# Two layers of cross-attention and experts on one core: value products cut to 64 channels, experts' weights split in pieces

## The chip, the cores and the metric

The kernel runs on one core of one Trainium2 chip, as one launch. The metric is the time of one execution on the device in microseconds (us), as a median of several runs. TensorE (PE in the profile) multiplies matrices, VectorE (DVE), ScalarE (ACT) and GpSimd (POOL) work on tiles, and SyncE (SP) starts most transfers. Each engine runs its own list of instructions in order and waits on semaphores that the other engines raise. Tiles lie in SBUF, TensorE's results in PSUM.

## The reference

Two layers on x (16 batches, 100 tokens each, D = 512), each of cross-attention and a mixture of experts, with residual sums. The context ctx (16 x 722 x 512) is the same in both layers. All numbers are float32.

```python
x = x + attention0(layernorm(x), ctx)   # 16 heads of 64 channels
x = x + experts0(layernorm(x))          # 8 experts, each takes its 400 best tokens, hidden 2048, exact Gelu
x = x + attention1(layernorm(x), ctx)   # 16 heads of 32 channels
x = x + experts1(layernorm(x))          # each token to its best expert, 200 places each, hidden 512, Relu

# attention, per batch and head
q = (x @ Wq + bq) * scale; k = ctx @ Wk + bk; v = ctx @ Wv + bv
out = softmax(q @ k.T) @ v              # 100 x 722 probabilities; heads side by side, then @ Wo + bo

# experts, per expert e with its tokens I
y = (act(x[I] @ W1[e] + b1[e]) @ W2[e] + b2[e]) * gate; new_x[I] += y
```

## The kernel before

**Products.** Each float32 operand is split into two parts, `hi` and `lo`, kept in the format that the profile names fp32r; `hi` is a copy, `lo` is the value minus `hi`. A product runs in three passes (`three_passes`, line 68): hi x lo, lo x hi, hi x hi, summed in PSUM. So each tile that TensorE reads is first copied (mostly on ScalarE) and then subtracted (VectorE, for experts' second weights GpSimd).

**Stages.** One after another: queries of layer 0; two attention passes of layer 0 (`attention_pass` with four tiles of 128 channels each, eight heads of 64 channels, `HP` = 2 heads in a tile); output projection and routing; the experts of layer 0 (`ffn_stage_turned`); queries of layer 1; one attention pass (16 heads of 32 channels, `HP` = 4); output and routing; the experts of layer 1 (`ffn_stage`). In the text "pass" or "attention pass" counts these three calls of `attention_pass`. The first one also splits each batch's context and keeps the parts in memory (`split_here`); the other two load the parts.

**An attention pass** loops over 16 batches, and in a batch over the heads. What every engine does for one head is a *slot*, and `slots()` (before: one list for all engines) gives the order of the steps:

- `scores`: on TensorE 4 matmuls of line 640 into `sc`, after the exponent of the head before has been taken (`exp_done`), since `sc` is one buffer. VectorE then takes the maximum (line 800), ScalarE the exponent with the row sum (line 718), and VectorE scales the probabilities by the inverse of the sum (`normalise`, lines 788 and 790).
- `turn`, for the head before: six transposes of the probabilities on TensorE into `tp` (line 648), a copy on ScalarE (line 724), and on VectorE a subtraction for the low part (line 809); together they give `pt`. VectorE scales right behind this subtraction.
- `unit`: a piece of the projections of the next batch's context, placed by the table `plan`: half a tile of K (twelve matmuls of 362 columns or 360) or a chunk of 121 keys of V (twelve matmuls of 512 columns). With eight heads a slot holds two units of K, or one or two of V, in turn (2, 1, 2, 2, ...); with 16 heads each slot has about one. `evacuate` takes the unit out of PSUM: ScalarE (lines 700, 703), then VectorE (lines 772, 777). With 16 heads (`DEFER`) this is done in the next slot. SP then moves K's low part beside the high one (`move_low`).
- `split` (first pass, slots 2 to 5): a piece of the context two batches on (VectorE line 820).
- `values`: probabilities times V, once all `HP` heads of a tile of 128 channels are turned (`k % HP == 0`), so in every second slot with eight heads and in every fourth with 16. The tile has two halves of 64 channels, `g` = 0 and 1, with `GH` heads each (1 or 2), and both are done in one go: 12 matmuls with heads of 64 channels (line 672), 24 with heads of 32 (lines 674 and 675). Then ScalarE copies one part of each half (line 742), VectorE adds the low part (line 832, with heads of 64 channels) and the bias (line 839), once for each head.

TensorE's list in a slot is scores, turn of the head before, units, `values`. VectorE's is maximum, subtraction for the turn, scale, evacuations, additions of `values`. ScalarE's list goes through `reorder`, which puts a turn ahead of the scores beside it. In the last batch of a pass there are no units of a next batch, and the scores of odd heads go to free banks of `up`.

**The experts of layer 0** go over 8 experts, each in four quarters of the hidden layer (`NQD` = 4, 512 hidden channels), a quarter in four pieces of 128 (`f`, `FQ` = 4). Per `f`, TensorE makes `hp` (12 matmuls with `w1`, line 68), and then `second` of the piece before: 12 matmuls with `w2` into `yp` (line 1818). Between them `hp` is activated on ScalarE (`h_val`, line 1723), cast on VectorE (`h_hi`, line 1763), and subtracted (`h_lo`, line 1765). The weights of the next quarter are split behind `f` = 1, each as one tile of 128 x 2048: `w_high` on ScalarE (line 1703 for `w1`, line 1704 for `w2`), `w1_low` on VectorE (line 1745), `w2_low` on GpSimd (line 1663). SP loads the quarter after next when both `lo` parts are done. GpSimd also writes each expert's result into memory (`scatter`) and fetches the tokens of the next one (`gather`), in the first quarter. TensorE transposes those tokens (`turn`) after the third quarter.

**The experts of layer 1** (`ffn_stage`) have the same parts with one quarter per expert and 200 tokens (lines 1444, 1445, 1457, 1478, 1488, 1490, 1409; `gather` begins with line 1399).

## Time and profile before

| | us |
| --- | --- |
| median of 3 runs (lowest, highest) | 4359.16 (4357.05, 4361.6) |
| the profiled execution: its time | 4363.52 |
| the profiled execution: its span, first to last instruction | 4361.8 |

Busy time of the engines over the span: PE 3746.2 us (86%), DVE 2683.1 (62%), ACT 1895.0 (43%), POOL 433.0 (10%).

By stage, between two times of the span (for the attention passes without the start and without the last batch, which has no units of a next one):

| stage | from, to | us | PE | DVE | ACT | POOL | PE clock |
| --- | --- | --- | --- | --- | --- | --- | --- |
| first attention pass | 165.0, 927.8 | 762.8 | 755.83 | 534.72 | 440.62 | 10.04 | 1.00 |
| second attention pass | 991.0, 1760.8 | 769.8 | 753.73 | 495.54 | 410.22 | 0 | 0.99 |
| experts of layer 0 | 2088.0, 2735.0 | 647.0 | 600.37 | 336.19 | 219.79 | 255.65 | 0.99 |
| third attention pass | 2904.0, 3929.9 | 1025.9 | 980.05 | 770.52 | 560.32 | 0 | 1.00 |
| experts of layer 1 | 4205.0, 4362.0 | 157.0 | 112.75 | 77.69 | 46.59 | 89.11 | 0.83 |

The PE clock is what the chip granted TensorE, as a share of full speed. Busy times of engines overlap, so they don't add up to the stage. Matmuls are pipelined, each beginning before the one ahead of it ends.

### The profile page before, as it was taken

To read this page: it belongs to the slowest core of one execution; us is meant where nothing else is said; L and a number is where in the kernel's file an instruction comes from. 1 tells how busy PE (TensorE), PEld (TensorE's weight loads), DVE (VectorE), ACT (ScalarE), POOL (GpSimd) and SP (SyncE) were. 2 spreads that over 40 slices of the span, in tenths; PEclk is the share of its full clock that TensorE was granted. 3 is DMA by queue.
4 is the path that set the end of the run, shared out by engine and by line. 5 is a ranking of instruction groups with operands and counts; after the bars stand their busy time and mean duration, and the time that the engine had idled before them with its cause. 6 is when DMAs were issued, how large, how long until landed. Compare 5 with 4: busy or idle time off the path is not lost. (4 is left out here: it accounts for less than half of the span.)

```text
span 4361.8 us, 59374 instructions
## 1 busy us (share of the span) xinstructions
PE 3746.2 (86%) x22074; PEld 3399.0 (78%) x22074; DVE 2683.1 (62%) x4927; ACT 1895.0 (43%) x3542; POOL 433.0 (10%) x221
## 2 busy tenths in 40 slices
PE   5799999987999999583899899479999999996656
PEld 4689998876999999463799899468888888885445
DVE  4477777764666666447455555447777777774544
ACT  2355555543555555310333333135555555553122
POOL 0000000000000000020353353000000000000225
PEclk9899999988999999695899999689999999996768
DMA  3544444424443343321443342342222322210344
GB/s 113 200 133 157 148 135 134 134 62 143 124 118 107 107 118 97 76 71 56 149 132 127 112 139 73 89 149 69 89 91 64 94 64 91 87 42 26 99 149 112
DMA packets 272628, 466.84 MB, mean 107 GB/s; under 512 B 49220, under 2 KB 181444, under 8 KB 260076
## 3 DMA queue, kind: packets, MB, share of 16 engines
q1 hardware_dynamic: 259308, 443.43, 32.7%
q0 software_dynamic: 13056, 19.86, 2.3%
q8 instruction: 170, 2.79, 0.3%
q14 instruction: 94, 0.77, 0.1%
HBM read 290.35 MB, written 101.76 MB: 90 GB/s over the span
## 5 line engine op out<-in xcount | busy, mean ns | idle before, releaser
L724 ACT ACTIVATE a_pt<-a_tp 121x600 fp32r<-121x600 f32 x512 | 343.9, 672 | 463.3 <-PE a_tp L648 463.3
L68 PE MATMUL a_up<-a_wv_hi,a_c_lo 128*121 128x512 f32 x1152 | 476.4, 414 | 78.0 <-DVE a_wv_lo L758 78.0
L718 ACT ACTIVATE a_work<-a_sc,a_neg_max 100x722 f32<-100x722 f32 x497 | 428.9, 863 | 220.3 <-DVE a_neg_max L800 217.3
L68 PE MATMUL a_up<-a_c_hi,a_wk_lo 128*128 128x362 f32 (+1 forms) x1536 | 524.1, 341 | 0.0
L68 PE MATMUL a_up<-a_c_lo,a_wk_hi 128*128 128x362 f32 (+1 forms) x1536 | 504.2, 328 | 0.0
L68 PE MATMUL a_up<-a_c_hi,a_wk_hi 128*128 128x362 f32 (+1 forms) x1536 | 504.0, 328 | 0.0
L640 PE MATMUL a_sc<-a_kx,a_q_in 128*100 128x362 f32 x1988 | 422.2, 334 | 53.6 <-ACT a_work L718 53.6
L800 DVE TENSOR_REDUCE a_neg_max<-a_sc 100x1 f32<-100x722 f32 x497 | 449.5, 904 | 18.8 <-PE a_sc L640 13.2
L68 PE MATMUL a_up<-a_wv_lo,a_c_hi 128*121 128x512 f32 x1152 | 457.2, 397 | 0.0
L68 PE MATMUL a_up<-a_wv_hi,a_c_hi 128*121 128x512 f32 x1152 | 456.6, 396 | 0.0
L648 PE MATMUL a_tp<-ident,a_work 100*121 100x100 f32 x3072 | 424.3, 276 | 35.4 <-DVE a_work L790 35.4
L700 ACT ACTIVATE a_kx<-a_up,a_bk 128x362 fp32r<-128x362 f32 (+1 forms) x768 | 388.3, 559 | 150.4 <-PE a_up L68 150.4
L648 PEld LDWEIGHTS a_tp<-ident,a_work 100*121 100x121 f32 x3072 | 397.6, 190 | 69.7 <-DVE a_work L790 67.7
L809 DVE TENSOR_TENSOR a_pt<-a_tp,a_pt 121x600 fp32r<-121x600 f32 x512 | 400.1, 781 | 79.2 <-ACT a_pt L724 68.5
L640 PEld LDWEIGHTS a_sc<-a_kx,a_q_in 128*100 128x100 f32 x1988 | 308.2, 167 | 110.1 <-ACT a_work L718 64.7
L772 DVE SCALAR_TENSOR_TENSOR a_k_low<-a_up,a_bk,a_kx 128x362 fp32r<-128x362 f32 (+1 forms) x384 | 228.3, 595 | 244.7 <-ACT a_kx L700 225.1
L901 POOL TENSOR_TENSOR k_x<-k_x,o_bo 100x1024 f32<-100x1024 f32 x16 | 42.5, 2695 | 2954.9 <-DMA k_x<-in_x 1674.2
L790 DVE TENSOR_SCALAR a_work<-a_work,a_row_inv 100x722 f32<-100x722 f32 x512 | 306.1, 598 | 17.9
L777 DVE TENSOR_TENSOR a_v<-a_up,a_v 121x512 fp32r<-121x512 f32 x288 | 198.4, 689 | 182.9 <-ACT a_v L703 182.7
L68 PEld LDWEIGHTS a_up<-a_wv_hi,a_c_lo 128*121 128x121 f32 x1152 | 212.7, 185 | 124.1 <-issue 78.9
L1763 DVE CAST f_h_hi<-f_h_val 128x400 fp32r<-128x400 f32 x128 | 147.7, 1154 | 250.2 <-ACT f_h_val L1723 250.2
L68 PEld LDWEIGHTS a_up<-a_c_lo,a_wk_hi 128*128 128x128 f32 x1536 | 290.7, 189 | 0.6
(279 smaller groups left out, 7291.0 us busy)
## 6 DMA issues: line engine op xcount, KB each, us to landing
f_w_raw<-in_L_w SPq DMA_DIRECT2D x80, 1024.0 KB
a_c_hi<-ctx_parts SPq DMA_DIRECT2D x32, 1452.0 KB, 6.5
a_c_lo<-ctx_parts SPq DMA_DIRECT2D x32, 1452.0 KB, 10.9
a_q_in<-queries SPq DMA_DIRECT2D x512, 50.0 KB, 2.2
a_c_raw<-in_ctx_t SPq DMA_DIRECT2D x16, 1452.0 KB, 6.6
ctx_parts<-a_c_hi SPq DMA_DIRECT2D x16, 1452.0 KB, 4.9
ctx_parts<-a_c_lo SPq DMA_DIRECT2D x16, 1452.0 KB, 8.9
a_kx<-a_k_low SPq DMA_DIRECT2D x256, 90.5 KB, 2.2
```

The source lines that it names most:

```text
L68: last = nc.tensor.matmul(out, w, m, start=(first and n == 0), stop=(final and n == len(todo) - 1))
L640: last_mm = nc.tensor.matmul(scores_at(k, last)[0:NQ, half, 0:KA], q_in[:, k, part], kx[:, 2 * t + k % 2, keys], start=(part == 1), stop=( ...
L648: mm = nc.tensor.transpose(tp[0:KR, j // 3, (j % 3) * NQ:(j % 3 + 1) * NQ], probs[:, s[2] % 2, j * KR:(j + 1) * KR], ident[0:NQ, 0:NQ])
L700: ins = nc.scalar.activation(kx[:, 2 * t + odd, lo:lo + n], up[bank_of[u]][:, 0:n], ACT.Identity, bias=bk[:, t:t + 1])
L718: nc.scalar.activation(probs[:, k % 2, 0:NK].rearrange("p (a n) -> p a n", a=2), scores_at(k, last)[0:NQ, :, 0:KH], ACT.Exp, bias=neg_max[ ...
L724: nc.scalar.activation(pt_part(s[2], 0), tp[0:KR, :, 0:3 * NQ].rearrange("p a (j q) -> p a j q", j=3), ACT.Copy).then_inc(t_hi, 1)
L772: ins = nc.vector.scalar_tensor_tensor(out=k_low[:, half, 0:n], in0=up[bank_of[u]][:, 0:n], scalar=bk[:, t:t + 1], in1=f32(kx[:, 2 * t, lo ...
L777: ins = nc.vector.tensor_tensor(v[:, vp, t, :, 1:3], v_block(u), f32(v[:, vp, t, :, 0::3]), ALU.subtract)
L790: nc.vector.tensor_scalar(probs[:, k % 2, 0:NK], probs[:, k % 2, 0:NK], row_inv[:, k % 2:k % 2 + 1], None, ALU.mult).then_inc(p_done, 1)
L800: nc.vector.tensor_reduce(neg_max[:, k % 2:k % 2 + 1], scores_at(k, last)[0:NQ, :, 0:KH], mybir.AxisListType.XY, ALU.max, negate=True).the ...
L809: nc.vector.tensor_tensor(pt_part(s[2], 1), tp[0:KR, :, 0:3 * NQ].rearrange("p a (j q) -> p a j q", j=3), f32(pt_part(s[2], 0)), ALU.subtr ...
L1763: nc.vector.tensor_copy(h_hi[:, f % 2], h_val[:, f % 2]).then_inc(h_hi_d, 1)
```

## The change

In the attention passes the value product is cut from a tile of 128 channels to a *group* of 64 (`GH` heads: one with 64 channels, two with 32). A batch has `NG` = `NH // GH` = 8 groups in every pass. A group's product runs in the slot two heads behind its last head: in every slot with heads of 64 channels, in every second with heads of 32. The single order of steps becomes one order per engine, written out in `slot`; `reorder` goes. On TensorE a slot is now scores, a first piece of the units (`ahead`, cut at `AHEAD` columns), `values`, turn of the head before, the other units. On VectorE it is maximum, evacuations and the `ahead` units' own, scale (`scaled`), additions of `values`, subtraction for the turn, the other evacuations, split; in the last batch the subtraction stands right behind the maximum. SP's list has the stores of `values` last.

In both expert stages `w_high`, `w1_low` and `w2_low` take a quarter of a tile (128 x 512) in place of the whole: a piece behind each `f` on ScalarE and VectorE, four in a row on GpSimd. The cast of `h_hi` on VectorE goes; ScalarE runs the activation of `hp` a second time with `h_hi` as its output. The semaphores count pieces; TensorE waits for all four of a quarter, as before for the whole, and SP loads behind the last piece.

```diff
+        NG = NH // GH
+        AHEAD = 3 * KA + 1
-        def slots(b, par, last):
...
-            for k in range(NH):
-                yield ("scores", k)
-                if k > 0:
-                    yield ("turn", b, k - 1)
...
-                if k % HP == 0 and (k > 0 or not first):
-                    yield ("values", b if k else b - 1, (k // HP - 1) % TT)
+        def cut(parts):
+            ahead, behind, cost = [], [], 0
+            for u, begin, end in parts:
+                for c in range(begin, end):
+                    half = ahead if cost < AHEAD else behind
+                    cost += 3 * (KA if u[0] == "k" else TW)
...
+            return ahead, behind
+        def slot(b, par, last, k, engine):
...
+            ahead, behind = cut([part for part in plan[k] if not (last and part[0][3])])
+            ahead, behind = list(with_evacuation(b, par, ahead)), list(with_evacuation(b, par, behind))
...
+            g = (k - 1) // GH - 1
+            if (g >= 0 or not first) and (k - 1) % GH == 0:
+                values = [("values", b, g) if g >= 0 else ("values", b - 1, g + NG)]
...
+            if engine == "pe":
+                return scores + ahead + values + turn + behind
+            if engine == "sp":
+                return scores + evacuated + ahead + behind + split + values
+            if engine == "act":
+                if last:
+                    return turn + scores + evacuated + ahead + behind + values
+                return evacuated + scores + ahead + values + turn + behind + split
+            if last:
+                return scores + turn + scaled + evacuated + ahead + behind + values
+            return scores + evacuated + ahead + scaled + values + turn + behind + split
...
             if last:
                 yield ("turn", b, NH - 1)
-                yield ("values", b, TT - 1)
+                for g in range(NG - 2 if GH == 1 else NG - 1, NG):
+                    yield ("values", b, g)
...
# TensorE, values
-                            pe.wait_ge(t_lo, head(vb, (t + 1) * HP - 1) + 1)
+                            pe.wait_ge(t_lo, head(vb, (g + 1) * GH - 1) + 1)
...
# VectorE
-                            if waiting is not None:
-                                normalise(b, waiting)
+                        elif s[0] == "scale":
+                            normalise(b, s[1])
...
# experts (both stages alike)
                 def w2_low(n, par):
-                    pool.wait_ge(w2_hi_d, n + 1)
-                    nc.gpsimd.tensor_tensor(w2_lo[:, par], w2_raw[:, par], f32(w2_hi[:, par]), ALU.subtract).then_inc(w2_lo_d, 1)
+                    for c in range(FQ):
+                        pool.wait_ge(w2_hi_d, n * FQ + c + 1)
+                        nc.gpsimd.tensor_tensor(w2_lo[:, par, c], w2_raw[:, par, c], f32(w2_hi[:, par, c]),
+                                                ALU.subtract).then_inc(w2_lo_d, 1)
...
                             nc.scalar.activation(h_val[:, f % 2], hp[f % 2][:], act_func,
                                                  bias=b1[:, bass.ds(m, 1)]).then_inc(h_val_d, 1)
-                            if f == 1 and (q < NQD - 1 or ahead(ep, last)):
-                                w_high((u + 1) % 2, i * NQD + (u + 1) // 2 + 1)
+                            nc.scalar.activation(h_hi[:, f % 2], hp[f % 2][:], act_func,
+                                                 bias=b1[:, bass.ds(m, 1)]).then_inc(h_hi_d, 1)
+                            if q < NQD - 1 or ahead(ep, last):
+                                w_high((u + 1) % 2, i * NQD + (u + 1) // 2 + 1, f)
...
                             dve.wait_ge(h_val_d, m + 1)
-                            nc.vector.tensor_copy(h_hi[:, f % 2], h_val[:, f % 2]).then_inc(h_hi_d, 1)
                             dve.wait_ge(h_hi_d, m + 1)
...
-                            if f == 1 and (q < NQD - 1 or ahead(ep, last)):
-                                w1_low(e * NQD + q + 1, (ep * NQD + q + 1) % 2)
+                            if q < NQD - 1 or ahead(ep, last):
+                                w1_low(e * NQD + q + 1, (ep * NQD + q + 1) % 2, f)
...
-                        pe.wait_ge(w1_lo_d, e * NQD + q + 1)
+                        pe.wait_ge(w1_lo_d, (e * NQD + q + 1) * FQ)
```

## Rows read from the trace of the kernel before

**Rows 1.** Waits of TensorE, third pass (line, for what: us in total, times, longest).

```profile
PE a_sc L640 <- ACT a_work L718: 45.9, 60, 0.8
```

**Rows 2.** Waits of TensorE, first pass.

```profile
PE a_sc L640 <- ACT a_work L718: 7.0, 14, 0.5
```

**Rows 3.** Waits of TensorE, experts of layer 0.

```profile
PE f_yp L1818 <- DVE f_h_lo L1765: 29.6, 25, 1.5
```

**Rows 4.** Timeline, third pass (start, duration, instruction, [idle before and what ended it]).

```profile
...
3315.31 0.25 PE L674 MATMUL a_pv<-a_pt,a_v 121*128 121x200 f32 x1
...
3317.97 0.83 PE L640 MATMUL a_sc<-a_kx,a_q_in 128*100 128x362 f32 x4
...
3318.64 0.78 PE L648 MATMUL a_tp<-ident,a_work 100*121 100x100 f32 x6
3318.89 1.32 DVE L839 SCALAR_TENSOR_TENSOR a_o_t<-a_pv,a_bv,a_pv_rest 32x100 f32<-32x100 f32 x4 [2.46 <-ACT a_pv_rest L742]
...
3319.20 0.41 PE L68 MATMUL a_up<-a_c_hi,a_wk_lo 128*128 128x360 f32 x1
...
3320.24 0.91 DVE L800 TENSOR_REDUCE a_neg_max<-a_sc 100x1 f32<-100x722 f32 x1
...
3321.09 0.33 PE L68 MATMUL a_up<-a_c_hi,a_wk_hi 128*128 128x360 f32 x1
3321.18 0.78 DVE L809 TENSOR_TENSOR a_pt<-a_tp,a_pt 121x600 fp32r<-121x600 f32 x1
...
3322.20 0.91 PE L640 MATMUL a_sc<-a_kx,a_q_in 128*100 128x362 f32 x4 [0.77 <-ACT a_work L718]
3322.37 0.60 DVE L790 TENSOR_SCALAR a_work<-a_work,a_row_inv 100x722 f32<-100x722 f32 x1
...
```

**Rows 5.** Groups of instructions, whole span (busy us, mean ns | idle before, releasers).

```profile
...
L772 DVE SCALAR_TENSOR_TENSOR a_k_low<-a_up,a_bk,a_kx 128x362 fp32r<-128x362 f32 (+1 forms) x384 | 228.3, 595 | 244.7 <-ACT a_kx L700 225.1 <-DMA a_kx<-a_k_low 2.9
...
L777 DVE TENSOR_TENSOR a_v<-a_up,a_v 121x512 fp32r<-121x512 f32 x288 | 198.4, 689 | 182.9 <-ACT a_v L703 182.7
...
L820 DVE TENSOR_TENSOR a_c_lo<-a_c_raw,a_c_hi 128x726 fp32r<-128x726 f32 x56 | 51.2, 914 | 3.0
...
```

**Rows 6.** Timeline of TensorE, last batch of the second pass.

```profile
1780.24 2.88 PE L672 MATMUL a_pv<-a_pt,a_v 121*128 121x200 f32 x12 [1.58 <-DVE a_pt L809]
...
1787.76 1.54 PE L648 MATMUL a_tp<-ident,a_work 100*121 100x100 f32 x6 [2.26 <-DVE a_work L790]
1790.88 2.88 PE L672 MATMUL a_pv<-a_pt,a_v 121*128 121x200 f32 x12 [1.58 <-DVE a_pt L809]
...
```

**Rows 7.** Timeline, experts of layer 0, around one wait for the hidden layer.

```profile
...
2296.94 4.90 POOL L1663 TENSOR_TENSOR f_w_lo<-f_w_raw,f_w_hi 128x2048 fp32r<-128x2048 f32 x1 [10.16 <-ACT f_w_hi L1704]
...
2297.66 4.41 DVE L1763 CAST f_h_hi<-f_h_val 128x400 fp32r<-128x400 f32 x1 [0.28 <-ACT f_h_val L1723]
...
2301.38 0.59 ACT L1723 ACTIVATE f_h_val<-f_hp,f_b 128x400 f32<-128x400 f32 x1 [3.75 <-PE f_hp L68]
...
2302.73 0.45 PE L1818 MATMUL f_yp<-f_h_hi,f_w_lo 128*128 128x400 f32 x1 [1.48 <-DVE f_h_lo L1765]
...
```

**Rows 8.** Busy times by window, experts of layer 0: us, PE, PEld, DVE, ACT, POOL, clock.

```profile
2088.00:2735.00 647.00, 600.37 (x3312) 584.28 (x3312) 336.19 (x348) 219.79 (x251) 255.65 (x104) 0.99 0.37 116
```

**Rows 9.** One tile, the raw weights: duration ns least/median/longest, first and last start.

```profile
L1630 SPq DMA_DIRECT2D f_w_raw<-in_L_w x32: 367/373/507, 2069.6 to 2669.7; - x32
...
L1703 ACT ACTIVATE f_w_hi<-f_w_raw x32: 1900/1905/1912, 2080.9 to 2699.1; 128x2048 fp32r<-128x2048 f32 x32
...
L1745 DVE TENSOR_TENSOR f_w_lo<-f_w_raw,f_w_hi x32: 2283/2293/6730, 2082.9 to 2701.0; 128x2048 fp32r<-128x2048 f32 x32
...
```

**Rows 10.** Timeline of GpSimd, experts of layer 0, around one scatter and gather.

```profile
2258.46 6.78 POOL L1663 TENSOR_TENSOR f_w_lo<-f_w_raw,f_w_hi 128x2048 fp32r<-128x2048 f32 x1 [14.29 <-ACT f_w_hi L1704]
...
2282.17 4.61 POOL L1663 TENSOR_TENSOR f_w_lo<-f_w_raw,f_w_hi 128x2048 fp32r<-128x2048 f32 x1
...
```

**Rows 11.** Groups of instructions, experts of layer 1 (busy us, mean ns | idle before).

```profile
...
L1399 POOL COPY f_rows_from<-slot_rows 100x2 uint32 (+1 forms) x7 | 11.4, 1623 | 0.0
```

More of the change, by code:

```diff
@@ new lines, in group @@
+        def group(b, g):
+            return b * NG + g
+        def cut(parts):
[4 more added lines that the diff above has]
+                    cost += 3 * (KA if u[0] == "k" else TW)
+                    if half and half[-1][0] == u:
+                        half[-1] = (u, half[-1][1], c + 1)
+                    else:
+                        half.append((u, c, c + 1))
+            return ahead, behind
@@ L443, in slots @@
+        def slots(b, par, last, engine):
+            for k in range(NH):
+                yield from slot(b, par, last, k, engine)
             if last:
                 yield ("turn", b, NH - 1)
-                yield ("values", b, TT - 1)
+                for g in range(NG - 2 if GH == 1 else NG - 1, NG):
+                    yield ("values", b, g)
         def rows_of(j):
@@ L467, in scores_at @@
             return up_all[:, 0:2] if last and k % 2 and k >= first_odd else sc
-        def reorder(steps):
-            out = []
-            for s in steps:
-                if s[0] == "turn" and out and out[-1][0] == "scores" and s[2] != out[-1][1]:
-                    out.insert(len(out) - 1, s)
-                else:
-                    out.append(s)
-            return out
         def batches(program):
@@ L548, in program @@
                         keep_parts(1, 1)
-                    for s in slots(b, par, last):
+                    for s in slots(b, par, last, "sp"):
                         if s[0] == "scores" and s[1] == 2 and more and not split_here:
@@ L622, in program @@
                     par_of[0] = par
-                    for s in slots(b, par, last):
+                    for s in slots(b, par, last, "pe"):
                         if s[0] == "scores":
@@ L710, in program @@
                 def program(b, par, last, half_b):
-                    steps = list(slots(b, par, last))
-                    for s in reorder(steps):
+                    for s in slots(b, par, last, "act"):
                         if s[0] == "scores":
@@ L833, in program @@
[L833 to L841 removed]
+                            _, vb, g = s
@@ L842, in program @@
+                            for j in range(GH):
+                                rows = slice(at * HALF + j * HD, at * HALF + (j + 1) * HD)
+                                ins = nc.vector.scalar_tensor_tensor(
+                                    out=o_t[rows, op, t, :], in0=pv[rows, (2 * at + j) * NQ:(2 * at + j + 1) * NQ],
+                                    scalar=bv[rows, t:t + 1], in1=pv_rest[rows, j * NQ:(j + 1) * NQ],
+                                    op0=ALU.add, op1=ALU.add)
                             ins.then_inc(o_done, 1)
@@ L1711, in y_bias @@
                                              bias=b2[:, bass.ds(e * DC + c, 1)]).then_inc(y_biased, 1)
-                w_high(0, 1)
+                for c in range(FQ):
+                    w_high(0, 1, c)
                 x_high(0, 0)
@@ L1753, in y_gate @@
                                                 None, ALU.mult).then_inc(y_ready, 1)
-                w1_low(0, 0)
+                for c in range(FQ):
+                    w1_low(0, 0, c)
                 x_low(0, 0)
```

175 lines of the change are left out of this document (80 added, 95 removed).

## The prediction

> **What bounds the kernel now.** I read the page first (TensorE busy 86% of the span), then the busy times by stage (the table above), then in each stage the waits of TensorE, and last the order of time around the longest of them. Where TensorE never waits, a faster engine beside it brings nothing, so the waits are what a new order can give back. In the third attention pass TensorE waits 60 times, 45.9 us in all, always for the exponent of the head before [rows 1]; in the first pass 14 times, 7.0 us [rows 2]; in the second the same view has no such row. In the first expert stage it waits 25 times, 29.6 us, for `h_lo` [rows 3].
>
> Why the third pass waits is seen in [rows 4]. In a slot that holds `values`, the product (24 matmuls, from 3315.31) ends where the next scores start, at 3317.97. Then VectorE has four bias additions, 1.32 us, from 3318.89, and they stand in its queue ahead of the maximum of those scores, which starts at 3320.24 although the scores were written by 3318.80. The exponent waits for that maximum. The scores behind the exponent could have started at 3321.26 (one step behind the matmul of 3321.09) and start at 3322.20: 0.94 us lost, and their block lasts 0.83 in place of 0.67 (3317.97 to 3318.64), so 1.1 us for an idle time of 0.77: 60 x 1.1 = 66 us. From the same rows, at full rate: scores 0.67, transposes 0.56, a K unit of twelve matmuls 2.06, `values` 2.66.
>
> **Term 1, third pass.** Nothing is removed: all matmuls, copies and additions remain. Moved: `values` is cut to one group (twelve matmuls, 1.33 us; two additions, 0.66) in every second slot, behind a first piece of the unit; the transposes follow it; VectorE now scales the probabilities before it adds and before it subtracts for the transposes. What is queued behind a wait: on TensorE a late `values` holds up the transposes and the rest of the unit; on VectorE the scale waits for the exponent with all of its slot behind it. I follow a slot from the start of its scores. Even slot (0.67 + 1.03 + 0.56 + 1.03 = 3.29 us): maximum 0.86 to 1.77; 1.05 later (3321.15 to 3322.20) the next scores may start, at 2.82, 0.47 to spare; scale done 1.82 behind the maximum (3321.15 to 3322.97), at 3.59; subtraction 0.78, done at 4.40, which is 1.11 into the next slot. Odd slot (4.62): maximum 1.14 to 2.05, next scores allowed at 3.10; scale done at 3.87; additions to 4.53; subtraction to 5.34, 0.72 into the next. The group's product needs the subtraction of the even slot, 1.11 into its own: it comes up at 0.67 + 1.03 = 1.70 behind a piece of a K unit, at about 1.37 behind a V chunk. So 0.26 to 0.59 to spare, and no wait in any slot. The units' evacuations on VectorE (0.60 and 0.69 [rows 5]) lie in the 1.05 for which it waits. I take the whole 66 us; bounds 35 (half of it stays) and 70.
>
> **Term 2, first and second pass.** Here a group is one head (six matmuls, 0.67 us) in every slot. VectorE's slot is now maximum 0.91, wait 1.05, scale 0.77, the group's additions about 0.6, subtraction 0.78, evacuations; the subtraction no longer fills the wait for the exponent, as it did at 3321.18 [rows 4]. With [rows 5] that is 5.3 us against 5.9 of TensorE in a slot with two K units, 4.8 against 4.7 with one V unit, 5.5 against 7.5 with two. In the second pass the excess of the short slot is taken back by the next one; the subtraction is done about 1.3 into a slot whose product comes up at 1.70: no wait before, none after, 0 us. The first pass has in slots 2 to 5 also the split of a later batch (0.91 each [rows 5]): VectorE's lag grows to about 3.3 us at slot 6, whose product then waits, 0.3 by this count, up to 0.9 with the roundings against it. In return go 14 waits of 0.50 idle, 0.8 lost each [rows 2]. I take 0; bounds -12 and +14.
>
> **Term 3, last batch of each pass.** Few units are left, and the chain is serial. In [rows 6] transposes last 1.54, copy and subtraction follow, and twelve `values` matmuls, 2.88, run only behind the subtraction of the head just transposed; from one such block to the next, two heads, 10.64 us. Afterwards a head's cycle is transposes, copy and subtraction (1787.76 to 1790.88, 3.12) and six matmuls, 1.44, which also cover the scale: 2 x 4.56 = 9.1. Three pairs of heads, and half a product less at the end: -6 in each of the first two passes; in the third, where the final product goes from 24 matmuls to twelve, I take -3. Sum -15; bounds -30 and 0.
>
> **Term 4, first expert stage.** Removed: the cast of `h_val` on VectorE. [Rows 7] show its cost: a cast lasts 4.41 us, until the subtraction of `w2` on GpSimd (4.90) ends, and TensorE waits 1.48. On average 29.6/25 = 1.18, with 0.3 to start again as in [rows 4] about 1.5: 25 x 1.5 = 37 us. Added: the activation a second time on ScalarE, 0.59. Moved: a quarter of the weights' split behind each f. That puts a new wait on the path: the last quarter of `w1_lo` is made behind f = 3, and TensorE needs it after only one more product. From the start of `h_val`: two activations of 0.5 to 0.6 and 0.63 (a quarter of 1.91 [rows 9] is 0.48, the rest a fixed part, both estimates) to `w1_hi`, during which VectorE makes `h_lo`; then 0.69 (a quarter of 2.29 is 0.57): about 2.5. TensorE began the product 0.3 earlier (0.16 of overlap between blocks in [rows 4], and a handover) and is free at 12 x 0.181 - 0.3 = 1.9 (600.37 us over 3312 matmuls [rows 8]). So 0.6 lost, 0.7 with the start, at two quarter borders an expert (the third is covered by the transposes of the next expert's tokens, the fourth by one more product): 17 x 0.7 = 12. Net -25; bounds -37 and 0.
>
> The port is the point to weigh. In [rows 9] `w1_lo` has 2.29 as median and 6.73 as longest, and GpSimd's subtraction, mostly 4.6 to 4.9, can last 6.78 [rows 10]: of two subtractions between SBUF tiles the one that begins second waits. The Trainium skill, "SBUF — State Buffer", section "SBUF: two separate sides", says that VectorE instructions with two SBUF inputs and GpSimd instructions that read SBUF exclude each other for a whole instruction; that would include `h_lo`, which no row here shows beside GpSimd's. By that rule the new pieces meet at every f. By rows: a piece on GpSimd is about 1.2 (4.61/4), and `h_lo` has two products, 4.4, for a chain of 2, so this is no term; where it may bite is rival C. The loads are issued later too, behind the last piece; the first 2 MB took 11.3 us from issue to use (2069.6 to 2080.9 [rows 9]), and the shortest time left is about 14.
>
> **Term 5, second expert stage.** It runs from gather to transposes to scatter, and GpSimd's copy of the row numbers ahead of each gather has a mean of 1.62 us [rows 11], held up by `w1_lo` of 2.29, of which a piece of 0.69 remains: (1.62 - 0.69) x 7 = 6.5. I take -7; bounds -15 and +3.
>
> **Sum.** -66 + 0 - 15 - 25 - 7 = -113. The profiled execution took 4363.5 us, the median of the runs 4359.2, 4.4 less: 4250.5 profiled, **4246 us** as a median. About 0.2% (9 us) is what a measurement of this kernel tells from no change.
>
> **Rivals.** (B) The third pass keeps waits: handovers eat the 0.47 or the 0.26, and half of term 1 goes, or all of it and term 3: 4285 to 4330. For it: margins of a few tenths; against: durations repeat to 0.01 us (1900 to 1912 ns [rows 9]). (C) The pieces bring nothing to the experts: the borders cost more, and in quarter 2 GpSimd is late. From scatter to the end of the gathers it takes 16.9 us (2265.24 to 2282.17 [rows 10]), begins that some 4 us later than before, and then has four pieces, 4.8, for a product due 6.5 into the quarter; with `h_lo` and `w1_lo` holding the port 1.3, it is on the edge, 7 us for each us that it is late. Terms 4 and 5 zero: 4278. (D) Slower: VectorE's new order makes each product wait for its subtraction. The passes have 384 groups; with a margin of about 0.3, all 113 us are used up when the subtraction comes 0.6 us later than I count in each of them; 0.75 later gives 4420. Against it: the handovers in [rows 4] are 0.03 (3321.15 to 3321.18). (F) More: the borders covered and the last batches shorter: 4195 to 4210.
>
> **How the numbers follow.** Forecast (4210 to 4285) 0.60, B 0.15, C 0.10, F 0.05, nothing measurable 0.03, D 0.07. Faster 0.90, same 0.03, slower 0.07. The range 4210 to 4315 leaves out F, D, no change and the upper part of B: 0.19.
>
> **What would show it.** Third pass: no wait of scores for the exponent; two slots in 7.9 us. First pass: waits moved from scores to `values`, in slot 6. Experts: no wait for `h_lo`, but 17 of about 0.6 before `f_hp` for `w1_lo`. The prediction is wrong if `values` waits for the subtraction in many slots, or if a border costs over 2 us.

## The result and the profile after

The changed kernel takes **4286.1 us** as a median of four runs (4283.5 to 4291.6), the kernel before 4360.2: a ratio of 0.9833, interval 0.9816 to 0.9850, 74 us less. The forecast was 4246 us, 113 less, with a range of 4210 to 4315. The two traces, placed stage beside stage, give (us):

| part | forecast | measured | from, to |
| --- | --- | --- | --- |
| term 1: third pass, first to last full batch | -66 | -68.2 | 1029.7, 961.5 |
| term 2: first and second pass, the same | 0 | -8.4 | 737.5 + 727.5, 733.7 + 723.0 |
| term 3: last batch of the three passes | -15 | -2.7 | 49.7 + 49.4 + 92.0, 52.1 + 50.8 + 85.6 |
| term 4: experts of layer 0 | -25 | **+8.2** | 637.6, 645.8 |
| term 5: experts of layer 1 | -7 | -10.8 | 154.3, 143.5 |
| the rest, whose code is the same | 0 | +6.7 | spans 4361.8, 4286.6 |

A pass is measured from its first maximum on VectorE to that of its last batch; a last batch from there to the last bias addition; the experts of layer 0 from their first to their last matmul of `hp`, those of layer 1 from their first to the end of the span. The rest is what the differences of the rows above (-81.9) leave of the spans' difference (-75.2).

A single trace places such a row to a few us only. The experts of layer 0 took 635 to 638 us in the four traces with the old code for them, and 642 to 646 in four with the new; a last batch of the first two passes took 49.3 to 53.8 in the seven traces with the changed kernel's code for it. So term 4 is a loss in all of them, and the gain of 6 us for each of the first two passes' last batches is in none; the exact sizes differ.

The page of the changed kernel gives the busy time by engine. VectorE has 174 us less: the casts, 171 us, are gone, `h_lo` and `w1_lo` take 70 us more, and for the rest its instructions overlap more in the record. ScalarE has 102 us more; its second activation is 89 us, the split in pieces 49 more than before.

```profile
span 4286.6 us, 60489 instructions
...
PE 3723.5 (87%) x22074; PEld 3420.5 (80%) x22074; DVE 2509.1 (59%) x4887; ACT 1996.8 (47%) x3942; POOL 418.8 (10%) x341
```

Busy times by window (from and to, us, then PE, PEld for TensorE's weight loads, DVE, ACT, POOL, clock), for the three passes without their last batch and the experts of layer 0:

```profile
165.00:924.00 759.00, 754.34 (x4550) 689.40 (x4549) 516.78 (x986) 435.52 (x878) 10.05 (x8) 1.00 0.45 144
989.70:1755.40 765.70, 749.22 (x4548) 691.68 (x4549) 471.26 (x933) 403.47 (x822) 0.00 (x0) 0.99 0.40 115
2911.60:3872.70 961.10, 960.54 (x6338) 903.28 (x6337) 754.34 (x1406) 584.08 (x1168) 0.00 (x0) 1.00 0.28 83
2085.00:2732.00 647.00, 601.17 (x3275) 587.62 (x3276) 210.82 (x308) 295.73 (x560) 238.98 (x195) 0.97 0.37 116
```

The third pass is now busy on TensorE for 960.5 of 961.1 us. The waits of TensorE (us in total, times, longest) that answer to [rows 1 to 3], in the third pass, in the first, and in the experts of layer 0 (there the first two rows of the list):

```profile
PE a_sc L659 <- ACT a_work L734: 0.6, 1, 0.6
```

```profile
PE a_up L68 <- DVE a_wv_lo L774: 25.3, 1, 25.3
PE a_pv L690 <- DVE a_pt L821: 4.7, 14, 0.3
```

```profile
PE f_hp L68 <- DVE f_w_lo L1763: 29.9, 17, 5.0
PE f_xp L1816 <- DVE f_xe_lo L1758: 6.0, 7, 0.9
```

Of the 60 waits for the exponent one is left. In the first pass the 14 waits moved from the scores to `values`, all in slot 6. The experts wait no more for `h_lo`, but 17 times for `w1_lo`: the number of the forecast, with 29.9 us in place of 12. Of these, 26.7 are six waits of 4.1 to 5.0 us, all at one border, behind the second quarter, in six of the eight experts. The timeline at one of them:

```profile
2195.08 1.01 POOL L1669 DMA_INDIRECT f_xg<-table,f_rows_from  x1 [0.30 <-issue]
...
2196.11 4.96 POOL L1677 TENSOR_TENSOR f_w_lo<-f_w_raw,f_w_hi 128x512 fp32r<-128x512 f32 x4
...
2197.06 4.45 DVE L1784 TENSOR_TENSOR f_h_lo<-f_h_val,f_h_hi 128x400 fp32r<-128x400 f32 x1 [3.17 <-ACT f_h_hi L1741]
...
2201.43 0.68 DVE L1763 TENSOR_TENSOR f_w_lo<-f_w_raw,f_w_hi 128x512 fp32r<-128x512 f32 x1
...
2202.16 0.70 PE L68 MATMUL f_hp<-f_xe_hi,f_w_lo 128*128 128x400 f32 x1 [4.13 <-DVE f_w_lo L1763]
...
```

Read it from the top: GpSimd ends its gather late and then does four pieces of `w2_lo` one behind the other, 4.96 us. VectorE's `h_lo` begins inside that and ends 0.4 us behind the last of the four: 4.45 us in place of 0.57 alone. The last piece of `w1_lo` stands behind it, and TensorE waits 4.13 us for that. No row of TensorE's list waits for `w2_lo`. The row of the matmul shows a second cost: it takes 0.70 us in place of 0.34, since behind this pause the granted clock is 0.50, its level of 1.2 GHz (before it 1.00, 2.4 GHz). The first `f` behind the six pauses is 1.6 to 2.8 us longer than the same `f` elsewhere (4.45). The clock by window, behind the pause and ahead of it (third column from the end):

```profile
2202.00:2206.00 4.00, 3.84 (x12) 3.80 (x13) 0.11 (x1) 0.00 (x0) 0.00 (x0) 0.50 0.69 210
2180.00:2195.00 15.00, 14.74 (x82) 14.68 (x82) 3.86 (x7) 6.38 (x13) 11.22 (x10) 1.00 0.85 216
```

### The profile page after: what moved, and what is told of

Same layout as the page of the kernel before. It is cut to its first block and busy times, and to the rows that moved or that the text cites. A ratio compares the mean times of both kernels' runs of the same rounds, so it can differ in the third digit from the quotient of the medians.

```text
span 4286.6 us, 60489 instructions
## 1 busy us (share of the span) xinstructions
PE 3723.5 (87%) x22074; PEld 3420.5 (80%) x22074; DVE 2509.1 (59%) x4887; ACT 1996.8 (47%) x3942; POOL 418.8 (10%) x341
## 5 line engine op out<-in xcount | busy, mean ns | idle before, releaser
L659 PEld LDWEIGHTS a_sc<-a_kx,a_q_in 128*100 128x100 f32 x1988 | 329.3, 168 | 35.7 <-issue 4.4
L1784 DVE TENSOR_TENSOR f_h_lo<-f_h_val,f_h_hi 128x400 fp32r<-128x400 f32 x128 | 98.7, 771 | 416.9 <-ACT f_h_hi L1741 416.9
L804 DVE RECIPROCAL a_row_inv<-a_row_sum 100x1 f32<-100x1 f32 x512 | 84.0, 164 | 374.2 <-ACT a_work L734 372.1
L68 PEld LDWEIGHTS a_up<-a_c_hi,a_wk_lo 128*128 128x128 f32 x1536 | 290.8, 189 | 0.9
```

Of the source, the lines that this page charges most:

```text
L68: last = nc.tensor.matmul(out, w, m, start=(first and n == 0), stop=(final and n == len(todo) - 1))
L659: last_mm = nc.tensor.matmul(scores_at(k, last)[0:NQ, half, 0:KA], q_in[:, k, part], kx[:, 2 * t + k % 2, keys], start=(part == 1), stop=( ...
L804: nc.vector.reciprocal(row_inv[:, k % 2:k % 2 + 1], row_sum[:, k % 2:k % 2 + 1]).then_inc(inv_done, 1)
L1784: nc.vector.tensor_tensor(h_lo[:, f % 2], h_val[:, f % 2], f32(h_hi[:, f % 2]), ALU.subtract).then_inc(h_lo_d, 1)
```

## Experiments

**The two halves alone.** The attention of the changed kernel with the experts of before, and the reverse (whole functions exchanged).

> The attention passes of the changed kernel with the experts of the kernel before. By the traces of the two kernels the third pass alone gave 73 us (15 steady batches, about 4.7 us each, and the last batch), the first two about 7 us between their first and their last batch, of which the last products behind them take some 5 back, and the experts of layer 0 took 8 and those of layer 1 gave 11. If these add up, this kernel takes about 4288 us, and its experts of layer 0 wait for h_lo as before. The rival is that the parts lean on each other (a stage that begins at another clock or with loads less far ahead): then it is off by more than 6 us from 4288.

> The experts of the changed kernel with the attention of the kernel before. If the stages add up: about 4357 us (+8 in the experts of layer 0, -11 in those of layer 1), which is no change that a measurement can tell. In the experts of layer 0 each quarter border but one waits about 0.5 us for w1_lo, and the border behind the second quarter about 4 us in six of the eight experts. The rival (C as forecast, the experts' parts bring nothing because the borders all cost more): every border would wait over 1 us.

Measured: attention alone **4279.6** us (ratio 0.9815, 0.9799 to 0.9831), experts alone **4361.1** (1.000, 0.999 to 1.001). So the attention brings 81 us and the experts' part nothing, as rival C's price for terms 4 and 5 had it. With the experts alone the border behind the second quarter waits as in the whole change (29.9 us in 17 waits); the rival of that run, that every border costs over 1 us, falls. The run with the attention alone is 8 us faster than the sum said, more than the 6 allowed. In its trace (of the fastest of its four runs, 4274.4 us) the last batches of the three passes are 1.5 to 2.7 us shorter than in the changed kernel, and the stretch from the second pass to the experts 3.6, though their code is the same. Why they vary is not shown for that stretch; for the last batches see below. So a term of a few us is read from its own stage.

**GpSimd's burst.** Two kernels that keep all work and change only the time at which GpSimd does its part. In the first the gather goes behind the pieces of the second quarter; in the second the pieces of that quarter go behind VectorE's.

```diff
# gather_later, experts of layer 0, GpSimd
-                        if q == 0 and ahead(ep, last):
+                        if q == 1 and ahead(ep, last):
                             gather(e + 1, 1 - ep)
# pool_after_vector, w2_low in quarter 1 only
+                    if behind_vector:
+                        pool.wait_ge(w1_lo_d, (n + 1) * FQ)
                     for c in range(FQ):
```

> The changed kernel with the gather of the next expert's tokens moved from the first quarter to behind the four pieces of w2_lo in the second. Nothing is removed. Theory P: the border behind the second quarter waits because GpSimd, late from scatter and gather, subtracts four pieces in one go (4.96 us), and VectorE's h_lo beside it lasts 4.45 us in place of 0.57; with the gather later GpSimd is not late, no four pieces stand in a row, and six borders lose 6.2 us each: the stage is about 37 us shorter, 4249 us in all. Rival Q: the border is long since the pieces lengthen the chain from h_val to w1_lo on ScalarE and VectorE, or since weights arrive late; then nothing changes (4286).

> The changed kernel with one wait more: in the second quarter GpSimd begins its four pieces only when VectorE has done its own four. GpSimd is then even later, its work the same. Theory P (VectorE stands still while GpSimd subtracts): the wait of 4 us for w1_lo at that border falls to about 0.5, the burst meets the h_lo of the next quarter's first piece instead and costs 1 to 3 us there, some 2 to 4 us less for an expert, 4262 to 4275 us. Rival C as forecast (GpSimd's lateness itself, through w2_lo): GpSimd ends 2 us later, so the stage is 10 to 15 us longer, about 4300.

Measured: **4252.3** us (ratio 0.9752) and **4249.7** us (0.9743). A typical expert takes 76.2 us in both, 82.9 in the changed kernel, 79.2 before. The second run is the one that decides: GpSimd ends later than in the changed kernel, and 36 us are gone, so its lateness as such costs nothing; what cost was VectorE beside it. The run gave more than expected: the `h_lo` that met the burst took 0.60 us, and only the `w1_lo` of the next piece was long (1.78), for which TensorE did not wait:

```profile
2197.27 7.08 POOL L1679 TENSOR_TENSOR f_w_lo<-f_w_raw,f_w_hi 128x512 fp32r<-128x512 f32 x5 [2.23 <-DVE f_w_lo L1765]
...
2200.90 0.60 DVE L1786 TENSOR_TENSOR f_h_lo<-f_h_val,f_h_hi 128x400 fp32r<-128x400 f32 x1 [3.72 <-ACT f_h_hi L1743]
...
2201.42 1.78 DVE L1765 TENSOR_TENSOR f_w_lo<-f_w_raw,f_w_hi 128x512 fp32r<-128x512 f32 x1
```

TensorE's wait for `w1_lo` in this kernel, and the durations of `h_lo` (in ns: least, median, longest):

```profile
PE f_hp L68 <- DVE f_w_lo L1765: 5.2, 17, 0.4
```

```profile
L1786 DVE TENSOR_TENSOR f_h_lo<-f_h_val,f_h_hi x128: 566/576/764, 2091.0 to 2697.2; 128x400 fp32r<-128x400 f32 x128
```

There are still 17 waits, now 5.2 us, 0.3 each: the plain borders of the forecast, which had about 0.6 for each.

**`w2_lo` on VectorE.**

```diff
                     nc.vector.tensor_tensor(w1_lo[:, par, c], ...).then_inc(w1_lo_d, 1)
+                    dve.wait_ge(w2_hi_d, n * FQ + c + 1)
+                    nc.vector.tensor_tensor(w2_lo[:, par, c], w2_raw[:, par, c], f32(w2_hi[:, par, c]),
+                                            ALU.subtract).then_inc(w2_lo_d, 1)
```

> The changed kernel with the pieces of w2_lo in the experts of layer 0 on VectorE, each behind its piece of w1_lo; GpSimd only scatters and gathers. VectorE gets 124 subtractions of about 0.69 us more, 85 us, in a stage where it is busy a third of the time. Theory P (VectorE stood still beside GpSimd's subtractions): no subtraction of VectorE in the steady part of this stage is over 1 us, all borders are alike at about 0.5, and the kernel takes 4246 to 4252 us, as with the gather moved. Rival: VectorE's longer list delays h_lo or w1_lo, and the borders cost more than 1 us: 4265 or more.

Measured: **4247.8** us (0.9741). All subtractions of VectorE in the steady part of the stage last the same now, and 85 us more work on it cost nothing (least, median, longest in ns; `w1_lo`, `w2_lo`, `h_lo`):

```profile
L1754 DVE TENSOR_TENSOR f_w_lo<-f_w_raw,f_w_hi x124: 679/684/687, 2095.0 to 2681.1; 128x512 fp32r<-128x512 f32 x124
L1757 DVE TENSOR_TENSOR f_w_lo<-f_w_raw,f_w_hi x124: 680/685/689, 2095.6 to 2681.7; 128x512 fp32r<-128x512 f32 x124
```

```profile
L1778 DVE TENSOR_TENSOR f_h_lo<-f_h_val,f_h_hi x126: 566/576/577, 2094.5 to 2689.9; 128x400 fp32r<-128x400 f32 x126
```

**The plain borders.** In the kernel with the gather moved, the pieces are placed two behind `f` = 0 and one each behind 1 and 2, on ScalarE and VectorE alike (VectorE's lines are shown).

```diff
+        pieces = [[0, 1], [2], [3], []]
...
-                                w1_low(e * NQD + q + 1, (ep * NQD + q + 1) % 2, f)
+                                for c in pieces[f]:
+                                    w1_low(e * NQD + q + 1, (ep * NQD + q + 1) % 2, c)
```

> The kernel with the gather moved, and the pieces placed earlier in a quarter: two behind f = 0, one each behind f = 1 and 2, none behind f = 3. Theory: the border waits because the last piece of w1_lo is made behind f = 3; now it is there a whole f earlier, the 17 waits for w1_lo go, and each border gives back 0.5 us: 8 to 11 us less than with the gather moved alone, about 4243 us. Rival: what waits there is h_lo's own chain or the loads; then no change against 4252.

Measured: **4242.6** us (0.9731), 9.7 less than with the gather moved alone; a typical expert takes 75.1. TensorE's list of waits in this stage has no row for `w1_lo` any more. The theory stands: what a plain border cost came from the place of the last piece.

**The last batch.** The order of ScalarE and VectorE in it, nothing else:

```diff
# ScalarE
-                    return turn + scores + evacuated + ahead + behind + values
+                    return values + turn + scores + evacuated + ahead + behind
# VectorE
-                return scores + turn + scaled + evacuated + ahead + behind + values
+                return scores + values + turn + scaled + evacuated + ahead + behind
```

> The changed kernel with another order in the last batch of each pass alone: ScalarE copies the rest of values ahead of the turn's copy and the exponent, VectorE adds it behind the maximum and ahead of the subtraction. Theory: a head takes 6.0 us there since each product waits for the bias addition of the product before, and that stands behind the exponent on ScalarE and behind subtraction and scale on VectorE; with the new order the chain is the one that was forecast, 4.4 to 4.7 us for a head, 8 to 9 us less in each of the first two passes and 3 to 8 in the third: 4262 to 4268 us in all. Rival: the low clock of TensorE there sets the cycle (scores, product and transposes one behind the other); then it stays near 6 us and the kernel at 4286.

Measured: **4258.9** us (0.9765), 27 less than the changed kernel: 15.0 and 13.5 in the last batches of the first two passes (52.1 to 37.1, 50.8 to 37.3), nothing in the third (85.6, 85.5). So the mechanism was right, the size too small, and the third pass's part wrong; why that pass gains nothing was not tried. First the changed kernel, its timeline in the last batch of the second pass:

```profile
1789.82 1.42 PE L667 MATMUL a_tp<-ident,a_work 100*121 100x100 f32 x6
...
1791.28 0.67 ACT L740 ACTIVATE a_pt<-a_tp 121x600 fp32r<-121x600 f32 x1 [4.04 <-PE a_tp L667]
1791.84 0.86 ACT L734 ACTIVATE a_work<-a_up,a_neg_max 100x722 f32<-100x722 f32 x1
...
1792.81 0.25 ACT L758 ACTIVATE a_pv_rest<-a_pv 64x100 f32<-64x100 f32 x1
...
1793.95 0.33 DVE L845 SCALAR_TENSOR_TENSOR a_o_t<-a_pv,a_bv,a_pv_rest 64x100 f32<-64x100 f32 x1
...
1794.42 1.57 PE L690 MATMUL a_pv<-a_pt,a_v 121*128 121x200 f32 x6 [1.98 <-DVE a_o_t L845]
1795.79 1.42 PE L667 MATMUL a_tp<-ident,a_work 100*121 100x100 f32 x6
...
```

The product of 1794.42 waits for the bias addition of the product before it, since both use the buffer `pv`; that addition waits for the copy at 1792.81, which stands in ScalarE's list behind the turn's copy and the exponent; and the turn stands behind the product. From transposes to transposes it is 5.97 us. Then the kernel with the new order:

```profile
1765.55 0.92 PE L690 MATMUL a_pv<-a_pt,a_v 121*128 121x200 f32 x6 [0.91 <-DVE a_pt L821]
...
1766.41 0.88 PE L667 MATMUL a_tp<-ident,a_work 100*121 100x100 f32 x6
1766.51 0.25 ACT L758 ACTIVATE a_pv_rest<-a_pv 64x100 f32<-64x100 f32 x1 [0.98 <-PE a_pv L690]
...
1768.03 0.78 DVE L821 TENSOR_TENSOR a_pt<-a_tp,a_pt 121x600 fp32r<-121x600 f32 x1 [0.34 <-ACT a_pt L740]
...
1768.86 0.92 PE L690 MATMUL a_pv<-a_pt,a_v 121*128 121x200 f32 x6 [0.91 <-DVE a_pt L821]
...
```

It takes 3.31 us for a head, not 4.4 to 4.7. The rest is the clock: the product's six matmuls take 0.92 and not 1.57, the transposes 0.88 and not 1.42. Busy times by window, the changed kernel's last batch and this one's (clock in the third column from the end):

```profile
1762.00:1808.00 46.00, 29.35 (x149) 26.12 (x148) 24.14 (x50) 16.68 (x37) 0.00 (x0) 0.68 0.05 13
```

```profile
1748.00:1779.00 31.00, 22.00 (x149) 18.91 (x148) 24.62 (x50) 16.15 (x37) 0.00 (x0) 1.00 0.07 19
```

These are 149 matmuls each time, at 0.68 and at 1.00. The low clock was an effect of the waits and not their cause, and went with them; so the rival falls as well. The changed kernel's own trace tells the two costs apart, since its clock stayed at 1.00 for the first heads of this batch:

```profile
1773.57 0.79 PE L667 MATMUL a_tp<-ident,a_work 100*121 100x100 f32 x6
...
1777.39 0.89 PE L690 MATMUL a_pv<-a_pt,a_v 121*128 121x200 f32 x6 [2.37 <-DVE a_o_t L845]
1778.12 1.32 PE L667 MATMUL a_tp<-ident,a_work 100*121 100x100 f32 x6
```

```profile
1766.00:1778.00 12.00, 5.65 (x41) 5.05 (x42) 7.79 (x16) 4.56 (x11) 0.00 (x0) 1.00 0.18 48
```

At full clock the changed kernel takes 4.55 us for this head, the new order 3.31; at the lower level the changed kernel takes 5.8 to 6.0. So the wait costs about 1.3 us for a head, and the clock as much again. That fits the few us by which last batches of the same code differ: in other traces the clock comes back to 1.00 for a few us, or falls at another head.

**Why the third pass waited.** Three kernels take the attention's change apart: additions held back in the kernel before; the same with half of them in each of the next two slots; and the changed kernel with VectorE's subtraction of the turn ahead of the scale again, as in the old order.

```diff
# adds_later: the kernel before, VectorE; additions() is the old code of the step
+                            while held:
+                                additions(*held.pop())      # behind the next slot's subtraction and scale
                         elif s[0] == "values":
-                            ... (the additions)
+                            held.append((s[1], s[2], half_b))
# adds_spread: the same, with half of the additions
+                            held.extend((s[1], s[2], half_b, part) for part in range(2))
# cut_only: the changed kernel, VectorE
-            return scores + evacuated + ahead + scaled + values + turn + behind + split
+            return scores + evacuated + ahead + values + turn + scaled + behind + split
```

> The kernel before with one move alone: VectorE's additions of values are held back until the maximum, the subtraction and the scale of the next slot are done. The product stays in one go for 128 channels, its place on TensorE stays, the experts stay. Theory: all that the third pass lost was that four additions stand ahead of the next maximum; a steady batch goes from 68.9 us to 64.2 to 64.5, as with the whole change, TensorE waits there for no exponent, and the kernel takes about 4292 us. Rival: the gain needs the product cut in two (2.66 us in one go are too long for a slot); then a batch stays above 66.5 and the kernel above 4325.

> The kernel before with the additions held back as in the run that only moved them, but half of them in each of the next two slots. The product stays in one go for 128 channels. Theory (what stalls the third pass is the sum of VectorE's work between two maxima against TensorE's slot: 0.91, 0.78, 0.84, 0.60 and the additions against 3.3 us): two additions in a slot still overfill it, 3.8 against 3.3, by half of what four did: TensorE's waits fall from 39 us to 10 to 25, a batch to 65.5 to 67.5, the kernel to 4290 to 4320. Rival A: spreading is enough, 64.2 to 64.5 and about 4270. Rival B: nothing but the cut helps, a batch stays at 68.6, 4333.

> The changed kernel with VectorE's old order in a slot: subtraction of the turn, then scale (and the additions ahead of both), so that of the attention's change the cut and TensorE's order remain. Counted as in the forecast, the scale is done some 1.3 us into the next slot, and the next maximum can start only then, 0.5 later than the scores allow: that uses up all that there was to spare. Theory (the cut and the new order are both needed in the third pass): scores wait again in the shorter slots, a steady batch takes 65 to 67 us in place of 64.2, the kernel 4298 to 4330. Rival (the cut alone does it): 64.2 to 64.5 and 4286 to 4291.

Measured, with a steady batch of the third pass in us (68.9 before, 64.2 after): additions held back **4333.1** (0.9937, 0.9920 to 0.9953), 68.6; spread **4395.6** (1.0079, 1.0063 to 1.0094), 68 to 73; cut only **4303.7** (0.9862, 0.9845 to 0.9878; four runs from 4296.7 to 4312.8), 66.1. TensorE's waits in the steady part of the third pass, in that order:

```profile
PE a_sc L640 <- ACT a_work L718: 39.9, 59, 0.7
```

```profile
PE a_sc L640 <- ACT a_work L718: 22.6, 65, 0.9
PE a_up L68 <- DVE a_k_low L772: 14.3, 13, 1.9
```

```profile
PE a_tp L667 <- DVE a_work L806: 12.8, 59, 0.2
```

My theory for the first of them fell. The additions went out of the maximum's way, and one slot later the next maximum came late all the same: four additions, 1.32 us, do not fit into a short slot, 3.3 us, beside the maximum (0.91), the subtraction (0.78), the scale (0.76) and a unit (0.60). By slot (maximum to maximum) the batch of before has 7.27, 3.35, 3.34, 3.18; with the additions held back 5.85, 4.73, 3.33, 3.12: the long time moved on by one slot. The gain of this kernel, 28 us, is mostly elsewhere, above all in the first pass: 48.3 us a batch, against 49.4 before and 49.1 with the change. Spread over two slots, the waits for the exponent nearly halve, as expected (22.6 us), but the kernel is slower: a batch's last additions are now a slot later, SP's store waits for them (it starts 13.3 us into the batch, 7.3 in the kernel before), and the moves of K's low part stand behind that store in SP's list. VectorE's evacuation of K then waits for such a move 13 times, 29.2 us, and TensorE for that evacuation 14.3, about once a batch:

```profile
DVE a_k_low L772 <- DMA a_kx<-a_k_low: 29.2, 13, 3.1
```

That wait was in none of the three accounts, so this run says nothing of the time that spreading alone gives. The cut, with TensorE's new order, keeps 2.8 of the 4.7 us of a batch; what waits there is not the scores, as was written, but the transposes, for the scale, 0.2 each. So moving the additions without the cut brings 0.3 us a batch, the cut without VectorE's new order 2.8, and the two together 4.7; VectorE's whole new order without the cut was not tried. In the first pass VectorE's new order costs: its full batches take 733.7 us with it, and 727.8 with the old one.

**The version that the runs point to.** It has the last batch's order, `w2_lo` on VectorE in both expert stages and the pieces early; a second kernel is the same with the splits of the first pass moved.

```diff
-            if split_here and 2 <= k < 2 + DC and b + 2 < NB:
-                split = [("split", b + 2, par, k - 2)]
+            if split_here and b + 2 < NB:
+                split = [("split", b + 2, par, c) for c in {2: [0], 3: [1, 2], 6: [3]}.get(k, [])]
```

> The version that the runs point to: the changed kernel with the last batch's order, w2_lo on VectorE in both expert stages, and the pieces of layer 0 early in their quarter. If the gains add up: 27 + 38 + 9 us less than the changed kernel, and in layer 1's experts some 4 to 8 (waits of 7.9 us for an h_lo that stood beside GpSimd): 4202 to 4212 us.

> The same with one more move: in the first pass the context's split goes from slots 2, 3, 4, 5 to 2, 3 (two pieces) and 6, so that slot 5, the one with least room on VectorE, has none. Theory (the product of one slot in a batch waits 0.3 us for a subtraction that the splits make late): the waits of values for the subtraction go, a steady batch of the first pass takes 48.3 to 48.5 in place of 49.1, as the second pass does, 9 to 11 us less. Rival: the 0.7 us come from the splits wherever they stand: no change.

Measured: **4201.7** us (0.9634, 0.9621 to 0.9647) and **4196.0** us (0.9622, 0.9609 to 0.9635), over twice the gain of the change. The gains add up. The experts of layer 1 gave 12 us in the first of the two (143.5 to 131.4), more than expected: `h_lo` took 1197 ns there in the mean beside GpSimd's pieces, and takes 370 now. The rows of VectorE in that stage, the changed kernel's and this one's (busy us, mean ns | idle before):

```profile
L1503 DVE TENSOR_TENSOR f_h_lo<-f_h_val,f_h_hi 128x200 fp32r<-128x200 f32 x32 | 38.3, 1197 | 45.6 <-ACT f_h_hi L1469 45.6
```

```profile
L1497 DVE TENSOR_TENSOR f_h_lo<-f_h_val,f_h_hi 128x200 fp32r<-128x200 f32 x32 | 11.8, 370 | 30.5 <-ACT f_h_hi L1460 30.5
```

With the splits moved, the 14 waits of `values` are gone and the first pass's full batches take 4.6 us less (733.7 to 729.2), which is the 4.8 us of those waits and half of what I expected: a batch is 48.8, not 48.4. What the other 0.4 us are was not tried; that the first pass can do 48.3 is shown by the kernel with the additions held back. As whole kernels the two differ by 5.6 us, and their intervals overlap; the difference is read from the stage.

## Why the prediction was right, and where it was not

The time lies within the range, but not for the reasons of the forecast alone. It is 1 us beyond the forecast's own band (4210 to 4285) and in that of rival B, whose mechanism, waits left in the third pass, did not come. What came is term 1, rival C's price for terms 4 and 5 (0; measured -2.6), and a term 3 that failed. That the time stayed inside the range is in part luck: terms 1, 2 and 5 gave 14 us more than forecast and made up for some of it. The prediction also named a border of over 2 us as a sign that it is wrong, and six borders waited 4.1 to 5.0 us.

- **Term 1 was right in size.** The 60 waits were counted as 66 us, all of which the new order was to give back, and 68.2 came; two slots take 8.0 us (64.2/8), 7.9 were forecast. But what [rows 4] show, additions ahead of a maximum, is not the whole reason: moving them alone gave the third pass 4 us (1029.7 to 1025.4). That the sum of VectorE's slot has to fit, which the count did hold, agrees with the slots of all three runs that took the change apart, as far as they can be read.
- **Term 2 was right in its mechanism.** The waits moved to `values`, in slot 6, 14 times 0.34 us; 0.3 was counted. That the passes gave 8.4 us and not 0 lies within the bounds. But 4.5 of them came in the second pass, where TensorE's list has no wait in the full batches before or after (48.6 us a batch, then 48.3); so "Where TensorE never waits, a faster engine beside it brings nothing" does not hold to the last 0.3 us. The additions held back alone give the same there; where the time lay is open.
- **Term 3 failed.** "Afterwards a head's cycle is transposes, copy and subtraction (1787.76 to 1790.88, 3.12) and six matmuls, 1.44": this left out that a product waits for the additions of the one before it, and that their copy stands behind the exponent on ScalarE. The cycle was 5.97 us, not 4.56. The first two passes lost 3.8 us where 12 were to come; the third gave 6.4 where 3 were taken; -2.7 in place of -15. And its 4.56 was made with durations at the lower clock: without the wait a head takes 3.31. The order of each engine's list in the last batch was in the diff; I had followed it for the steady slots alone.
- **Term 4 failed, in the sentence on the port.** "A piece on GpSimd is about 1.2, and `h_lo` has two products, 4.4, for a chain of 2, so this is no term" takes it that VectorE waits for one piece. Four stood in a row, for the reason that rival C names (GpSimd is late from scatter and gather in quarter 2), and VectorE came between none of them. C had the place, but priced it as a late `w2_lo`, for which nobody waited. Without the burst the term is as forecast: 79.2 to 76.2 us for an expert, 24 us for eight, with the 17 borders at 0.5 each (the stage is 8.7 us shorter with the pieces early) where 0.7 was counted.
- **Term 5** was -10.8, within its bounds. The copy of the row numbers fell from 1.62 us [rows 11] to 0.77, 5.9 us for seven, where 6.5 was counted; TensorE's waits for the gathered tokens fell from 21.7 to 12.9 us. The term left out the same burst as in layer 0: `h_lo` stood beside it here too, and without it the stage gives 12 us more. The rows of the copy after the change, and of the waits before and after:

```profile
L1406 POOL COPY f_rows_from<-slot_rows 100x2 uint32 (+1 forms) x7 | 5.4, 774 | 0.0
```

```profile
PE f_xp L1517 <- DMA f_xg<-table,f_rows_from: 21.7, 6, 4.1
```

```profile
PE f_xp L1530 <- DMA f_xg<-table,f_rows_from: 12.9, 7, 2.8
```

- **The sum.** By the two traces the forecast time was 38 us too low (40 by the medians): 33 by term 4, 12 by term 3 and 7 by stages that did not change; the other terms gave 14 us more than forecast.

## What to carry to other kernels

Cutting work in pieces does not by itself let another engine in: where the pieces stand in a row, the other engine can wait for all of them. So look where the engine that does them comes late from something else, and see there what the other one has to do beside it. When a wait is put down to an instruction that stands in the way, count the whole slot of that engine against the slot of the one that waits; moving the instruction only moves the wait if the sum does not fit. And follow each engine's list through the stage that runs without cover, the last batch here, where the release of a buffer, queued behind an exponent that has nothing to do with it, sets the cycle.

## What the runs showed of the hardware

With VectorE and GpSimd both subtracting between SBUF tiles, VectorE's `h_lo` stood still not for one GpSimd instruction (1.26 to 1.31 us) but for a row of them: it took 4.45 to 5.18 us in six places of the changed kernel's experts of layer 0, and 4.5 to 5.2 us in six of those of layer 1, in place of 0.57 and 0.37. The Trainium skill, "SBUF — State Buffer", section "SBUF: two separate sides", says that of a VectorE instruction with two SBUF inputs and a GpSimd instruction that reads SBUF the one that starts first gets a shared port pair for the whole instruction, and the other is blocked. The trace agrees that VectorE waits, and now also for `h_lo`, of which no row of before could tell; but it waited longer than for one instruction. Elsewhere VectorE did get in between: in the kernel where GpSimd waits for VectorE, an `h_lo` beside the row took 0.60 us, and the `w1_lo` behind it took 1.78 and came ahead of the last of the five pieces. What decides between the two was not tried.

The granted clock of TensorE followed the order of the lists: the last batch of the second pass ran at 0.68 as the mean of 46 us, from 1778 us on at 0.50, the lower level of 1.2 GHz, and at 1.00 (2.4 GHz) with the waits for the bias additions gone, with as many matmuls.
